# A macaron block with experts: normalising on ScalarE, and split fp16 second products in the last two phases

**Profile.** The page is one execution under the profiler, slowest core; times in us unless marked ns, Lnnn a source line. Parts: engine busy times, 40 slices in busy tenths (PEclk is TensorE's granted clock), DMA queues, the critical chain, the costliest instruction groups (busy, mean ns, idle before and its releaser), DMA issues.

```text
span 340.3 us, 6493 instructions
## 1 busy us (share of the span) xinstructions
PE 284.3 (84%) x2338; PEld 242.2 (71%) x2338; DVE 228.4 (67%) x819; ACT 159.6 (47%) x201; POOL 179.1 (53%) x181
## 2 busy tenths in 40 slices
PE   0240019988999999999997798999999999999994
PEld 0240007767878879798886577888888888888884
DVE  5959897878767788779399888788498470111213
ACT  1588404546642551555644213454853263365051
POOL 4700288787217877841020078888634787781140
PEclk9999999999999999999999989999999999999999
DMA  6984026973403345445300022588520363741022
GB/s 209 340 217 122 10 69 143 190 154 87 94 7 80 85 99 75 101 97 128 79 2 2 0 71 71 65 200 192 119 34 25 86 147 77 148 101 40 0 64 62
DMA packets 70495, 33.13 MB, mean 97 GB/s; under 512 B 49600, under 2 KB 66368, under 8 KB 70464
## 3 DMA queue, kind: packets, MB, share of 16 engines
q1 hardware_dynamic: 66368, 24.33, 31.5%
q0 software_dynamic: 4096, 8.40, 10.3%
HBM read 14.88 MB, written 6.29 MB: 62 GB/s over the span
## 4 chain that ended last, share of the span: by engine, by line
PE 72%; issue 9%; SPq 7%; POOL 4%; DMA 4%; ACT 2%; DVE 1%; DVEq 0%; POOLq 0%; ACTq 0%
PE ps L1551 30%; PE ps L1531 22%; PE ps L1573 7%; PE ps L1563 4%; SPq L309 4%; POOL fetched L417 3%; PE ps L1621 3%; PE ps L1622 2%; PE ps L1611 2%; DMA fetched<-rows,places 1%; DMA xin<-fetched 1%; ACT yt L661 1%; DMA rows<-xn 1%; SPq L310 1%; PE ps L1603 1%
## 5 line engine op out<-in xcount | busy, mean ns | idle before, releaser
L417 POOL DMA_INDIRECT fetched<-rows,places x128 | 130.8, 1022 | 90.9 <-DVE places L1099 56.6
L1551 PE MATMUL ps<-hf,w2f 128*128 128x256 f32 x512 | 130.5, 383 | 2.5 <-ACT yt L661 1.4
L1531 PE MATMUL ps<-xin,w1s 128*128 128x256 f16 x768 | 103.8, 277 | 11.4 <-DMA xin<-fetched 11.4
L647 ACT ACTIVATE hf<-ps,gelu_scale 128x1024 f32<-128x1024 f32 x64 | 71.1, 1113 | 75.5 <-PE ps L1531 59.9
L1551 PEld LDWEIGHTS ps<-hf,w2f 128*128 128x128 f32 x512 | 88.7, 190 | 13.2 <-ACT hf L647 2.1
L1531 PEld LDWEIGHTS ps<-xin,w1s 128*128 128x128 f16 x768 | 75.1, 99 | 31.9 <-DMA xin<-fetched 12.0
L1139 DVE TENSOR_TENSOR yf<-ps,top_s 128x512 f32<-128x512 f32 x32 | 22.0, 688 | 37.1 <-PE ps L1563 35.0
L661 ACT ACTIVATE yt<-ps,wide_scale 128x512 f32<-128x512 f32 x32 | 21.9, 684 | 32.8 <-PE ps L1551 32.8
L1573 PEld LDWEIGHTS ps<-ys,onehot 128*128 128x128 f16 x512 | 30.9, 98 | 4.6 <-issue 1.8
L1573 PE MATMUL ps<-ys,onehot 128*128 128x128 f16 x512 | 33.4, 219 | 0.6 <-DVE x L1153 0.5
L1109 DVE TENSOR_SCALAR onehot<-iota,idx_s 128x256 f16<-128x256 f16 x128 | 30.2, 317 | 5.0 <-PE ps L1573 4.9
(11 more groups left out here) (107 smaller groups left out, 281.2 us busy)
## 6 DMA issues: line engine op xcount, KB each, us to landing
rows<-xn SPq DMA_DIRECT2D x16, 256.0 KB, 3.3
w1f<-in_L_ffn_w_dram SPq DMA_DIRECT2D x2, 1024.0 KB, 9.1
fetched<-rows,places POOLq DMA_INDIRECT x128
x<-in_L_attn_x_dram SPq DMA_DIRECT2D x3, 512.0 KB, 8.1
out_dram<-x SPq DMA_DIRECT2D x3, 512.0 KB, 3.2
x<-in_L_attn_x_dram SPq DMA_DIRECT2D x2, 256.0 KB, 3.2
xin<-fetched SPq DMA_TRANSPOSE x32
out_dram<-x SPq DMA_DIRECT2D x2, 256.0 KB, 2.5
```

The lines of the kernel that those rows point to most:

```text
L417: nc.gpsimd.indirect_dma_start(out=fetched[:, k % RING, b, :], out_offset=None, in_=rows_d[p], in_offset=bass.IndirectOffsetOnAxis(ap=plac ...
L647: nc.scalar.activation(hf[:, n % BUFS, :], ps[:, lo:lo + 2, :].rearrange("p a s -> p (a s)"), ACT.Gelu, scale=gelu_scale[:, :]).then_inc(g ...
L1531: last = nc.tensor.matmul(ps[:, 2 * (n % 2) + j, m * SLOTS:(m + 1) * SLOTS], w1s[:, a, e, k4 * P:(k4 + 1) * P], xin[:, n // 2 % RING, :, e ...
L1551: last = nc.tensor.matmul(dst, w2f[:, e, k4, :], hf[:, n % BUFS, slots], start=(k4 == 0), stop=(k4 == HC - 1))
```

**Timings so far.**

| | before |
|---|---|
| time, median of 3 (lowest to highest) | 341.16 us (340.66 to 342.52) |
| profiled execution, its own time | 342.11 us |
| its span in the profile | 340.3 us |
| busy: TensorE (PE) | 284.3 us, 84% |
| busy: VectorE (DVE) | 228.4 us, 67% |
| busy: GpSimd (POOL) | 179.1 us, 53% |
| busy: ScalarE (ACT) | 159.6 us, 47% |
| first products (L1531), busy | 103.8 us |
| second products (L1551), busy | 130.5 us |
| GELU (L647), mean of one | 1113 ns |
| fp32 to fp16 cast of 128 x 512 on ScalarE (L668), mean of one | 617 ns |

**Task.**

```python
def _L0_ffn_ref(x, gate_w, w1, w2):       # x here: (16, 256, 128), E = 8 experts, H = 512
    cap = int(2.0 * T / E)                # 64 tokens of each sequence for each expert
    probs = softmax(einsum('BTC,CE->BTE', x, gate_w))
    top_p, top_idx = top_k(transpose(probs, (0, 2, 1)), cap)
    xin = take_along_axis(x[:, None], top_idx[..., None], axis=2)
    h = gelu(einsum('BElC,ECH->BElH', xin, w1), approximate=False)
    y = einsum('BElH,EHC->BElC', h, w2) * top_p[..., None]
    return zeros.at[b_idx, top_idx].add(y)
def _L0_attn_ref(x, W_in, b_in, log_A, B_vec, C, D):
    u = einsum('btd,de->bte', x, W_in) + b_in
    h_seq = linear_scan(a=-exp(log_A), b=u * B_vec)   # along t
    return einsum('bts,sd->btd', h_seq, C) + x * D
x = x + 0.5 * _L0_ffn_ref(_layernorm(x), gate_w, w1, w2)
x = x + _L0_attn_ref(_layernorm(x), ...)
x = x + 0.5 * _L0_ffn_ref(_layernorm(x), gate_w, w1, w2)
```

**Modification.** Three things, and a new order of all the engines' programs around them.

The layer norm of chunks 4 to 15 and of all scan chunks is applied by ScalarE (`Identity` with a scale and a bias per row) and no longer by VectorE; VectorE makes the bias, minus mean times rstd, in one small operation (`norm_shift`). Phases 6 and 7 (units 48 to 63) are taken out of `WIDE`: there the output of GELU is split into a high fp16 half by ScalarE (`high`) and a low one by VectorE (`h_parts`), and the second product is made of twelve fp16 matmuls of 128 x 256 in place of four in fp32. The halves lie in the place of `w1f`. The skip by D stays a product on TensorE. In the order, `down` follows its `up` later in the last phases, `scores(5)` stands ahead of `up(2, 0)`, ScalarE normalises and casts chunks 4 and 5 ahead of `gelu(0)`, and `turn_y(31)` ahead of `scatter_first(28)`; elsewhere items move by a few places.

```diff
@@ -68,7 +68,9 @@

     ROUTED = [(0, 1), (2, 3), (4, 5), (6, 7)]

-    WIDE = {0: (0, 1, 2, 3), 1: (0, 1, 2, 3), 2: (0, 1, 2, 3), 3: (0, 1, 2, 3), 4: (0, 1, 2, 3), 5: (0, 1, 2, 3), 6: (0, 1, 2, 3), 7: (0, 1, 2, 3)}
+    PRE = 2 * len(ROUTED[0])
+
+    WIDE = {0: (0, 1, 2, 3), 1: (0, 1, 2, 3), 2: (0, 1, 2, 3), 3: (0, 1, 2, 3), 4: (0, 1, 2, 3), 5: (0, 1, 2, 3)}
...
         hf = sb("hf", [P, BUFS, HC * SLOTS])
+
+        hs = w1f[:, :, :].rearrange("p e h -> p (e h)").bitcast(FP16).rearrange("p (u a s) -> p u a s", u=BUFS, a=2)
...
@@ -154,6 +158,8 @@
         var_eps_a = sb("var_eps_a", [P, 2, CT])
         rstd_a = sb("rstd_a", [P, 2, CT])
         act_spare = sb("act_spare", [P, 1])
+        shift = sb("shift", [P, 2, CT])
+        shift_a = sb("shift_a", [P, 2, CT])
...
@@ -395,6 +401,8 @@

             def ffn_rstd(c):
                 pool.wait_ge(ln_var, c + 1)
+                if c >= 2:
+                    pool.wait_ge(normed, c - 1)
                 nc.gpsimd.tensor_tensor(rstd[:, c % 2, :], var_eps[:, c % 2, :], half_neg[:, :], ALU.pow).then_inc(ln_rstd, 1)
...
@@ -596,10 +606,28 @@
             def tables(function):
                 nc.scalar.activation(act_spare[:, :], half_neg[:, 0:1], function)

+            def normalise(tiles, r, shifts, z):
+                for t in range(CT):
+                    last = nc.scalar.activation(z[:, t, :], x[:, tiles.start + t, :], ACT.Identity, bias=shifts[:, t:t + 1],
+                                                scale=r[:, t:t + 1])
+                return last
+
+            def ffn_norm(c):
+                act.wait_ge(shifted, c - PRE + 1)
+                if c >= 2:
+                    wait_halves(act.wait_ge, c - 2)
+                normalise(tiles_of(c), rstd[:, c % 2, :], shift[:, c % 2, :], zf[:, c % 2]).then_inc(normed, 1)
+
+            def att_norm(a):
+                act.wait_ge(shifted_a, a + 1)
+                if a > 0:
+                    act.wait_ge(zt_ready, a)
+                normalise(tiles_of(a), rstd_a[:, a % 2, :], shift_a[:, a % 2, :], za).then_inc(z_ready, 1)
+
...
@@ -649,6 +677,7 @@

             def high(n):
                 act.wait_ge(gelu_done, n + 1)
+                act.wait_ge(w1_split, PAIRS)
                 if n >= BUFS:
                     act.wait_ge(down_done, n - BUFS + 1)
                 nc.scalar.activation(hs[:, n % BUFS, 0, :], hf[:, n % BUFS, :], ACT.Copy, scale=h_scale[:, :]).then_inc(h_high, 1)
...
-            junk = hs[:, :, :, :].rearrange("p u a s -> p (u a s)")
+            junk = onehot[:, :, :, :, :].rearrange("p u b q t -> p (u b q t)")
...
@@ -705,232 +735,269 @@
             act.wait_ge(w_scaled, 1)
             for q in range(PAIRS):
                 w1_high_part(q)
-            act.wait_ge(w_scaled, 2)
-            for q in range(PAIRS):
-                w2_high_part(q)
             act.wait_ge(att_in, 6 * 16)
             nc.scalar.activation(exp_a[:, :], log_a[:, :], ACT.Exp).then_inc(loga_exp, 1)
             tables(ACT.Gelu)
+            w2_high_part(0)
+            w2_high_part(1)
+            w2_high_part(2)
+            w2_high_part(3)
+            ffn_norm(4)
             xn_high_cast(4)
+            ffn_norm(5)
+            xn_high_cast(5)

             gelu(0)
-            xn_high_cast(5)

             gelu(1)
             y_copy(0)
+            ffn_norm(6)
             xn_high_cast(6)

             gelu(2)
             y_high_copy(0)
+
+            gelu(3)
+            ffn_norm(7)
             xn_high_cast(7)
-
-            gelu(3)
...
@@ -985,6 +1052,21 @@
                     dve.wait_ge(rows_out[q - 2], 2 * 16)
                 nc.vector.tensor_copy(xn[:, q % 2, j * CT:(j + 1) * CT, 0, :], zf[:, c % 2, :, :]).then_inc(xn_high, 1)

+            def norm_shift(c):
+
+                dve.wait_ge(ln_rstd, c + 1)
+                if c >= 2:
+                    dve.wait_ge(normed, c - 1)
+                nc.vector.scalar_tensor_tensor(shift[:, c % 2, :], mv[:, c % 2, :, 0], -1.0, rstd[:, c % 2, :],
+                                               ALU.mult, ALU.mult).then_inc(shifted, 1)
+
+            def att_norm_shift(a):
+                dve.wait_ge(att_rstd, a + 1)
+                if a >= 2:
+                    dve.wait_ge(z_ready, a - 1)
+                nc.vector.scalar_tensor_tensor(shift_a[:, a % 2, :], mv_a[:, a % 2, :, 0], -1.0, rstd_a[:, a % 2, :],
+                                               ALU.mult, ALU.mult).then_inc(shifted_a, 1)
+
             def xn_low_part(c):
                 q, j = c // 2, c % 2
                 dve.wait_ge(xn_high_act if c in ACT_HIGH else xn_high, casts(c))
@@ -995,12 +1077,6 @@
                 dve.wait_ge(x_updated, a + 1)
                 statistics(tiles_of(a), stats_a[:, :])
                 variance(stats_a[:, :], mv_a[:, a % 2], var_eps_a[:, a % 2, :], att_var)
-
-            def att_norm(a):
-                dve.wait_ge(att_rstd, a + 1)
-                if a > 0:
-                    dve.wait_ge(zt_ready, a)
-                normalise(tiles_of(a), mv_a[:, a % 2], rstd_a[:, a % 2, :], za).then_inc(z_ready, 1)

             def att_constants():
...
             build(31)
+            y_weigh(21)
+
+            h_parts(48)
+            y_weigh(22)
+
+            h_parts(49)
             y_weigh(23)
+
+            h_parts(50)
+
+            h_parts(51)
+            y_weigh(24)
+
+            h_parts(52)
             x_update(10)
+
+            h_parts(53)
+
+            h_parts(54)
+            y_weigh(25)
+
+            h_parts(55)
+
+            h_parts(56)
             x_update(11)
-            y_weigh(24)
-            y_weigh(25)
+
+            h_parts(57)
+
+            h_parts(58)
             y_weigh(26)
+
+            h_parts(59)
             y_weigh(27)
+
+            h_parts(60)
             y_weigh(28)
+
+            h_parts(61)
+
+            h_parts(62)
             x_update(12)
             y_weigh(29)
+
+            h_parts(63)
             x_update(13)
             y_weigh(30)
             y_weigh(31)
...
@@ -1651,16 +1759,16 @@
             up(1, 1)
             down(0, 0)
             down(0, 1)
+            scores(4)
             down(1, 0)
             down(1, 1)
-            scores(4)
+            scores(5)
+
+            up(2, 0)
             turn_y(0)
-
-            up(2, 0)
             up(2, 1)
...
             up(62, 0)
+            down(59, 1)
+            up(62, 1)
+
+            up(63, 0)
             scatter(24)
-            down(59, 1)
+            up(63, 1)
+            down(60, 0)
             scatter(25)
-            down(60, 0)
+            down(60, 1)
             turn_y(29)
-            down(60, 1)
+            down(61, 0)
             scatter(26)
-            down(61, 0)
+            down(61, 1)
             scatter(27)
-            down(61, 1)
-            up(62, 1)
-
-            up(63, 0)
+            down(62, 0)
             turn_y(30)
-            up(63, 1)
-            down(62, 0)
             down(62, 1)
             down(63, 0)
             down(63, 1)
+            turn_y(31)
             scatter_first(28)
-            turn_y(31)
             scatter_first(29)
             scatter_first(30)
             scatter_first(31)
```

More of the change, by code:

```diff
@@ L314, in _ @@
                 sp.dma_start(dst[:, :], src.rearrange("(c a) -> c a", a=1)).then_inc(att_in, 16)
-            for c in range(4):
+            for c in range(PRE):
                 rows_write(c)
@@ L761, in _ @@
             gelu(15)
+            att_norm(0)
             y_high_copy(4)
             y_high_copy(5)
+            zt_copy(0)
+            y_copy(7)
+            bt_make(0)
             gelu(16)
-            y_copy(7)
+            y_high_copy(6)
+            att_norm(1)
             gelu(17)
-            y_high_copy(6)
-            zt_copy(0)
-            gelu(18)
             y_high_copy(7)
-            bt_make(0)
-            gelu(19)
             zt_copy(1)
             bt_make(1)
+            gelu(18)
+            ffn_norm(8)
+            xn_high_cast(8)
+            y_copy(8)
+            gelu(19)
+            att_norm(2)
+            y_high_copy(8)
+            ffn_norm(9)
+            xn_high_cast(9)
             gelu(20)
-            y_copy(8)
+            y_copy(9)
             gelu(21)
@@ L867, in _ @@
             gelu(42)
-            y_high_copy(17)
-            y_high_copy(18)
             gelu(43)
+            y_copy(20)
+            y_high_copy(19)
             gelu(44)
-            y_copy(20)
             gelu(45)
-            y_high_copy(19)
+            y_copy(21)
             gelu(46)
-            y_copy(21)
+            y_copy(22)
             gelu(47)
-            y_copy(22)
             y_high_copy(20)
+            gelu(48)
+            high(48)
+            y_copy(23)
+            gelu(49)
             y_high_copy(21)
-            y_copy(23)
-            gelu(48)
-            gelu(49)
+            high(49)
+            gelu(50)
             y_high_copy(22)
+            gelu(51)
+            high(50)
+            y_copy(24)
```

(188 more changed lines are left out.)

596 lines of the change are left out of this document (286 added, 310 removed).

**After the run.** Run time went up by 1.5%.

| | before | after |
|---|---|---|
| time, median | 340.91 us | 346.54 us (345.99 to 347.24) |
| ratio to the kernel before, 95% interval | | 1.015 (1.012 to 1.018) |
| profiled execution, its own time | 342.11 us | 347.24 us |
| its span in the profile | 340.3 us | 345.4 us |
| first product of unit 0 / 28 / 32 / 48 starts at | 50.0 / 162.4 / 207.0 / 271.6 us | 51.7 / 163.3 / 213.0 / 277.7 us |

The account below looks back on a forecast made before the run. The prediction took TensorE to bound the last two phases, busy without a gap from 280 to 320 us. Minus 6.9, plus 1.7, minus 0.5 made minus 5.7 us: 335.5 us, 8 times in 10 between 331.0 and 341.0.

Parts of the forecast that it names:

- Second products, minus 6.9 us: In the last two phases, fp16 second products in place of fp32 save TensorE 0.43 us in each of 16 units.
- Tail, plus 0.7 us: At the end, one more partial scatter, three quarters of 0.89 us, stands between last turn and last scatter.
- Start, plus 1 us: At the start, scores(5) stands ahead of the third unit and ScalarE normalises before the first GELU: estimated 1 us more.
- Elsewhere, minus 0.5 us: Elsewhere VectorE loses four 365 ns operations a chunk; TensorE lacks only 4.2 us from 160 to 200 us: 0.5 us back.
- The rival, 349 us, by ScalarE's order: In twenty chunks ScalarE waits for rstd and normalises ahead of GELUs; TensorE loses 0.7 us each, 14 us; slower: 0.10.

**Why the prediction was wrong.**

The forecast was 335.5 us, 331.0 to 341.0; the kernel takes 346.5, against 340.9 before. The main cause: moving the normalising to ScalarE, with the new order of all programs that was made with it, costs some 10.5 us, and the fp16 products give back some 5. With the second products put back to fp32 the changed kernel took 351.5 us, 3.1% above the kernel before. The new order loses with either engine: with the normalising back on VectorE the changed kernel took 349.2 us. More than half of the new idle time of TensorE, 5.1 of 9.3 us, lies between the first products of units 28 and 48 (of 64; a unit is one expert's 256 token slots), at the change from the first expert layer over the scan layer to the second. By what it waits for, the growth is in the wait for transposed tokens, 11.4 us before and 20.2 after: SyncE works its queue in order, and tokens stand behind transfers that wait for normalised chunks (43.0 us, 16.8 before) and behind a store. Moving two such places on that queue, and nothing else, gave back 3.1 us (343.4 us); the rest is not traced to its cause by a run.

Point by point:

- *Second products, minus 6.9 us, "off the path".* The size of the work was right: 130.5 to 124.0 us, minus 6.5. Casts and splits of GELU's output took 1.15 and 1.36 us (forecast 1.1 and 1.28), and in the changed kernel no second product waited for them. What came off the time in the new order is 5.0 us, the difference to the same kernel with fp32; the noise of the two series (3 to 8 us) does not tell this from 6.5. In the traces part of it goes into waits for tokens late in the kernel, 0.4 us with fp32 and 2.2 with fp16. Against the kernel before, fp16 with the new order of the last two phases alone, with a store of finished rows at the better of two places on SyncE's queue, took 341.2 us, a ratio of 0.999 (0.996 to 1.002): TensorE had 6.1 us less work, and what feeds it did not come sooner.
- *Tail, plus 0.7 us.* From the last turn to the end the kernel before takes 7.9 us, the changed one 8.5: plus 0.6, right.
- *Start, plus 1 us.* The first product of unit 0 starts 1.65 us later (50.0 to 51.7 us), for another reason than ScalarE's normalising ahead of the first GELU: that GELU waits 2.4 us for TensorE in both kernels. TensorE had the first tokens 4.7 us after their transposition was issued, where it took 2.9. In both kernels GpSimd issued an indirect fetch in between, 0.1 us behind it in the changed kernel, 1.0 us behind it in the kernel before. That this is the cause was not tried.
- *Elsewhere, minus 0.5 us: the step that failed.* The sum said that VectorE loses operations and that TensorE lacks only 4.2 us from 160 to 200 us, so little could change, and it gave the new order no price. A slack of 4.2 us bounds a gain. It bounds no loss. All of the change but fp16 measured plus 10.5 us. That stretch lost another 1.3 us, and the next one, 200 to 230 us, lost 3.3 us of TensorE's time. The forecast never asked which queue carries the normalised chunk onward and what stands behind it there.
- *The rival, 349 us, by ScalarE's order.* Near in time, not by its mechanism: TensorE's waits for ScalarE are 4.6 us in both kernels. The mechanism is real in the old order, where normalising alone took 354.3 us and these waits rose to 13.8 us; in the new order, with the same work, they are 4.9 us, and the wait for tokens is 17.3 in place of 11.5. Its chance, 0.10, was too small.

Either part alone loses, the new order with VectorE normalising (349.2 us, fp16 included) and ScalarE's normalising in the old order (354.3 us); together, with fp16, they took 346.5. The order is made for ScalarE, and their prices don't add up.

On the queue, the Trainium skill says ("DMA: Bandwidth & Descriptors", section "Anatomy of one DMA — SWDGE (gpsimd) path") that DMA engines do not wait on semaphores, and that any such wait is held on the issuing sequencer before dispatch. That section is on GpSimd's path; SyncE's queue here behaves alike: nothing started on it from 68.8 to 74.3 us, while it waited for one chunk.

Open, as no run tested it: the loss between units 28 and 48. Rows name three places of the new order. The last top-k round of the second layer's first phase now stands behind VectorE's work on the first layer's last results and comes 6.25 us later (moving two scan chunks up, and moving the softmax and the first top-k rounds up, did not bring the routing forward). A scatter right behind the last turn waits 2.5 us for those results. And chunk 12 stands ahead of tokens on SyncE's queue, before the 2.1 us wait at 226 us. Open too is the start.

**What to carry to other kernels.**

When work moves to another engine, follow its result to the queue that carries it on, and list what stands behind it there: a transfer that waits on an in-order queue delays all that follow, even those whose data are ready. A saving in the bounding engine's busy time counts only if its inputs come sooner too; here 6.5 us less work was worth some 5 us against the same order with fp32, and some 6 us less was worth nothing against the order of before. Price a new order of the programs as a term of its own, with both signs, and put early what feeds the bounding engine, and late what only stores.

**What the runs showed of the hardware.**

- A wait can cost more than its length, but need not. After the changed kernel's 1.9 us wait before 81.8 us TensorE ran at the lower level of its clock (1.2 GHz): the next six matmuls took 1.46 us, where six of the same form take 0.82 or 0.83 elsewhere, and the mean granted clock from 76 to 86 us was 0.83. After a wait of 6.5 us in another run six took 1.46 us as well. With the wait gone, by two moves on SyncE's queue, the clock stayed at 1.00. But in the changed kernel with fp32 second products a wait of the same 1.9 us at the same place, before 83.3 us, was followed by six that took 0.83 us, as was the 2.1 us wait at 226 us. What decides it these runs do not show.
- ScalarE's `Identity` with scale and bias by row takes 482 ns for 128 x 128 fp32; VectorE's operation with the same two scalars 365 ns. The four of a chunk in a row took 1.65 us on ScalarE (at 208 us, changed kernel) and 1.12 on VectorE (at 178 us, before). Moving it relieves one engine and lengthens the chain.
- TensorE had the kernel's first tokens 2.9 us after the issue of their small transposing DMA in one kernel and 4.7 us in the other.
